# VectorE's order of preparatory work in a fused layer norm, attention and FFN kernel

### What is the reference?

```python
xn = layernorm(x)                                   # x: 8 x 1024 x 256
# attention: 16 heads of 16, q = k = v = xn by heads, causal
w = softmax(mask(q @ k.T / sqrt(16)))
attn = w @ v
# FFN with weights that differ by batch: HID = 1024
lt = xn[:, 1:17]; even = lt[:, ::2]; odd = lt[:, 1::2]
m1 = (even[:, :4, :, None] * odd[:, :4, None, :]).reshape(B, 1024, 256)
m2 = (even[:, 4:, :, None] * odd[:, 4:, None, :]).reshape(B, 256, 1024)
h = gelu(xn @ (W1 + scale * m1).T + b1)
ffn = h @ (W2 + scale * m2).T + b2
out = x + attn + ffn
```

### Which lines change?

It changes VectorE's program alone. In the numbers of pairs: the second half of turn_xn moves from pair 6 to 5, scale_odd and W1's addition from 9 to 7, the two pair splits from 10 and 11 to 9 and 9, xt's split from 13 to 11 (behind the burst and its gelu splits), W1's split from 14 to 13, and W2's additions from 15 and 16 to 14 and 15. In pair 17 the split of W2's first half goes ahead of the evacuation of attention's output instead of behind it.

```diff
-LN_STATS, LN_RSTD, LN_APPLY, TURN_XN, SPLIT_PAIR, ADD_B2 = 1, 3, (3, 4), (4, 6), (10, 11), (7, 7)
-SCALE_ODD, ADD_M1, SPLIT_XT, SPLIT_M1, ADD_M2, COPY_V, SPLIT_M2 = 9, 9, 13, 14, (15, 16), 16, (17, 0)
+LN_STATS, LN_RSTD, LN_APPLY, TURN_XN, SPLIT_PAIR, ADD_B2 = 1, 3, (3, 4), (4, 5), (9, 9), (7, 7)
+SCALE_ODD, ADD_M1, SPLIT_XT, SPLIT_M1, ADD_M2, COPY_V, SPLIT_M2 = 7, 7, 11, 13, (14, 15), 16, (17, 0)
@@ in VectorE's loop over the pairs @@
+                    if p == SPLIT_M2[0] and more:
+                        dve.wait_ge(w2_half_free, b + 1)
+                        split_m2(0)
                     if b == 0 and p == 1:
                         dve.wait_ge(acc_in[0], 16 * QUARTERS)
                     if b == 0 and p == FIRST_B2:
                         for t in range(DT):
                             add_b2(0, t)
                     if p not in bursts(b) and not end:
                         evac_slots()
-                    if p == SPLIT_M2[0] and more:
-                        dve.wait_ge(w2_half_free, b + 1)
-                        split_m2(0)
                     for what, *arg in behind(b, p):
```

### What does the profiler show before the change?

How to read it: one execution, slowest core, us unless ns; L and a number is a source line. 1 busy time by engine, 2 the same in 40 slices (tenths; PEclk the granted TensorE clock), 3 DMA queues, 4 the chain that set the end, 5 groups by cost and what they waited for, 6 DMA issues and landing times.

```text
span 836.9 us, 17829 instructions
## 1 busy us (share of the span) xinstructions
PE 802.0 (96%) x6952; PEld 414.8 (50%) x6952; DVE 677.5 (81%) x1436; ACT 690.5 (83%) x748; POOL 247.7 (30%) x532
## 2 busy tenths in 40 slices
PE   3899999999999999999999999999999999999996
PEld 2534545545454554545445454454544555454453
DVE  6998999868998689877998689995899868973353
ACT  3798888888878897888878888788887888878884
POOL 2233143232422333133331324323143232422321
PEclk9999999999999999999999999999999999999999
DMA  6897665883759655696548865596566873712202
GB/s 220 198 218 155 158 183 170 140 184 113 183 152 200 117 172 119 174 194 145 159 103 197 171 160 151 136 167 164 141 181 171 141 168 119 193 27 51 64 1 38
DMA packets 248434, 123.41 MB, mean 147 GB/s; under 512 B 198504, under 2 KB 215456, under 8 KB 247456
## 3 DMA queue, kind: packets, MB, share of 16 engines
q1 hardware_dynamic: 245872, 121.07, 61.2%
q10 hardware_dynamic: 2480, 1.22, 0.5%
HBM read 81.30 MB, written 40.95 MB: 146 GB/s over the span
## 4 chain that ended last, share of the span: by engine, by line
PE 71%; DVE 25%; DMA 2%; issue 1%; ACT 1%; SPq 0%; DVEq 0%
PE o_ps L589 22%; PE work L610 20%; PE work L632 15%; PE scores L569 12%; DVE w_lo L776 4%; DVE w_first L812 3%; DVE xt_lo L776 3%; DVE xt_w L812 2%; DVE w_hi L773 2%; DMA xn<-x 2%; DVE o_sb L847 2%; DVE o_sb L851 1%; DVE acc L854 1%; DVE xt_hi L773 1%; DVE v_ones L784 1%
## 5 line engine op out<-in xcount | busy, mean ns | idle before, releaser
L482 ACT ACTIVATE probs<-scores 128x1024 f32<-128x1024 f32 x576 | 558.1, 1024 | 99.2 <-PE scores L569 99.1
L474 POOL TENSOR_SCALAR_AFFINE_SELECT probs<-probs 128x256 f32<-128x256 f32 x512 | 242.0, 492 | 566.9 <-ACT probs L482 563.3
L589 PE MATMUL o_ps<-probs,v_ones 128*17 128x512 f32 (+3 forms) x3072 | 282.9, 488 | 0.0
L569 PE MATMUL scores<-q_stack,k_stack 64*128 64x512 f16 (+3 forms) x1536 | 183.6, 328 | 1.3 <-ACT probs L482 1.1
L569 PEld LDWEIGHTS scores<-q_stack,k_stack 64*128 64x128 f16 x1536 | 58.8, 93 | 172.9 <-ACT probs L482 117.7
L589 PEld LDWEIGHTS o_ps<-probs,v_ones 128*17 128x17 f32 x3072 | 71.6, 97 | 133.4 <-issue 124.0
L610 PE MATMUL work<-xt_hi,w_hi 128*128 128x512 f32 x256 | 106.8, 417 | 13.4 <-DVE o_sb L861 10.4
L632 PE MATMUL work<-g_hi,w_hi 64*128 64x512 f32 x512 | 109.0, 422 | 0.0
L847 DVE STREAM_TRANSPOSE o_sb<-o_ps 128x512 f32<-128x512 f32 x64 | 45.6, 712 | 75.7 <-PE o_ps L589 75.1
L632 PE MATMUL work<-g_hi,w_lo 64*128 64x512 f32 x512 | 106.2, 411 | 0.0
L632 PE MATMUL work<-g_lo,w_hi 64*128 64x512 f32 x512 | 104.5, 405 | 0.0
(11 more groups left out here) (73 smaller groups left out, 609.4 us busy)
## 6 DMA issues: line engine op xcount, KB each, us to landing
q_dram<-xt_pair SPq DMA_DIRECT2D x31, 512.0 KB, 4.6
q_stack<-q_dram SPq DMA_DIRECT2D x62, 256.0 KB, 4.1
k_stack<-k_dram SPq DMA_DIRECT2D x124, 128.0 KB, 4.0
w<-w1t SPq DMA_DIRECT2D x8, 1024.0 KB, 7.8
k_dram<-xt_pair SPq DMA_DIRECT2D x16, 512.0 KB, 3.1
acc<-x SPq DMA_DIRECT2D x32, 256.0 KB, 6.2
out<-acc SPq DMA_DIRECT2D x126, 64.0 KB, 2.3
xn<-x SPq DMA_DIRECT2D x30, 256.0 KB, 4.2
```

Of the source, the lines that this page charges most:

```text
L474: pool.affine_select(out=blk, in_=blk, compare_op=ALU.is_ge, fill=0.0, base=0, pattern=[[0, 2], [1, P]], channel_multiplier=-1).then_inc(m ...
L482: act.activation(probs[:, slot % RING, 2 * half:2 * half + 2, :].rearrange("p h q -> p (h q)"), scores[:, half, :], ACT.Exp, scale=EXP_SCA ...
L569: last = pe.matmul(scores[:, half, h * BANK + at:h * BANK + at + n], k_stack[rows, g % 2, half, kb * P:(kb + 1) * P], q_stack[rows, g % 2, ...
L589: last = pe.matmul(o_ps[VW * j:VW * j + VC, half, q0 % BANK:q0 % BANK + n], v_ones[:, kb, heads_of(g).start + 2 * j, :], probs[:, slot % R ...
```

### How fast was the old version?

| | |
|---|---|
| median of 3 runs | 836.98 us |
| profiled execution | 838.62 us, span 836.9 us |
| PE busy | 802.0 us (96%) |
| PEld busy | 414.8 us (50%) |
| DVE busy | 677.5 us (81%) |
| ACT busy | 690.5 us (83%) |
| POOL busy | 247.7 us (30%) |
| granted TensorE clock | 0.998 of full speed |
| chain that ended last | PE 71%, DVE 25%, DMA 2%, issue 1%, ACT 1% |

### Faster or slower?

The kernel now needs 2.9% more time.

The changed kernel took 860.29 us (median of 4 runs, 859.68 to 864.8) against 837.02 us: 1.0286 times as long, 95% interval 1.0249 to 1.0323. It is 23 us slower, where 12 us faster was forecast. The profiled execution took 864.8 us, its span is 863.1 us, and its mean granted clock is 0.977, against 0.998 before. It is the slowest of the four; the other three lie within 0.7 us of each other, at clocks of 0.981 to 0.983. What follows is read from it, so its parts add up to about 4.5 us more than the median's.

A forecast was written before the change was run, and what follows sets the result against it. TensorE was taken to bound the kernel, busy 802.0 of 836.9 us. 837.0 less 10.4 us at batch ends and 1.6 us behind gelu copies gave 825.0 us, range 822.5 to 830.5 us.

The forecast's parts named there:

- the addition goes into the 4.64 us of idle time: Before 378.19 us on VectorE: W1's addition (3.26 us) fits its idle time, leaving 1.4 us to spare.
- The rival: xt lands 4.4 us after VectorE asks in pair 7; 3.0 us lost per batch, 21 us in all, 846 us; chance 0.05.
- The boundary step: At batch ends VectorE reaches the boundary transpose 2.8 us earlier, so TensorE's wait of up to 1.5 us vanishes: 10.4 us gained.
- the 2.4 us behind copies to gelu: TensorE's wait on gelu copies: x's load comes 2.8 us earlier, TensorE 1.5 us earlier, taking away say 1.6 us.

### Why was the prediction wrong?

**The main cause.** scale_odd, moved to pair 7, reads xt, the transposed activations of the next batch, which come back from DRAM by a store and a reload. It waits there for the reload, and pair 8's evacuation and add_ffn stand behind it in VectorE's order. VectorE waited 31.3 us there in 7 batches, TensorE stood 25.2 us in pair 9 for the bank that add_ffn empties, and its matmuls took 13.1 us more in sum. With VectorE's order as changed and only this wait taken out (scale_odd reading old rows) the kernel took 833.65 us instead of 860.29; with only the second transposes, scale_odd and W1's addition moved in the old kernel it took 862.23 us. Of the 25.2 us, 4.4 are not owed to the wait: in batch 0 that much stayed when it was taken out.

**The step that failed: "the addition goes into the 4.64 us of idle time".** VectorE was idle for 4.64 us ahead of pair 8's evacuation at 378.19 us, and the prediction took this as room for any work. The idle time was free of work, but the operation that was put into it needed data that wasn't there. In the kernel before, the reload's 16 issues ran from 371.63 us for 11.0 us, and the eighth, the last that scale_odd needs, stood here:

```profile
376.57 0.64 SPq L370 DMA_DIRECT2D xt_w<-xt_dram  x1
```

At the median of 2.7 us from issue to landing it landed near 379.3 us, by this estimate, where VectorE would ask at about 373.6. With 3.6 us for scale_odd and the addition, 2.0 us for the evacuation and 0.7 us for the transpose, the bank would be free near 385.6, against TensorE at 383.3: some 2.3 us of stall in each of 7 batches, an estimate to be had from the old trace before the change. With the addition and the transposes moved alone, the stalls of the six batches behind batch 0 were 2.4 to 2.7 us. The forecast put nothing in the sum for it.

**The move of the transposes to pair 5 didn't bring xt forward as one pair would.** Their buffer is that of the first transposes, so VectorE now waits for that store to land (21.0 us in 7 waits, none before). The reload started 12.5 us ahead of the moment when TensorE was ready in pair 9 (279.70 against 292.17), where it had been 11.7 us (371.63 against 383.3): 0.8 us sooner, not one pair's 4.6 us. And the issues were slower in that batch, 8.2 us from the first to the eighth against 4.9 us before (371.63 to 376.57).

**The rival was named, with a chance of 0.05.** A reload of xt that lands 4.4 us after VectorE asks, and 3.0 us of stall per batch, was the prediction's strongest way to the slower side. Measured were 31.3 / 7 = 4.5 us and 25.2 / 7 = 3.6 us; without batch 0, whose 6.8 us are for the most part VectorE's own work, the stalls are 3.1 us in the mean. So its mechanism was right. That its size was near is luck, as the 4.4 us was assumed and not worked out. Its chance was wrong: the trace had the issue and the landing time, and neither was read. Its total of 846 us left out the clock.

**The clock was in no term.** Directly behind a stall the granted clock was 0.50 (1.2 GHz) where before it stayed at 1.00, and the W1 products took 0.63 instead of 0.40 us. In the 4 us behind each of the seven stalls it was 0.50 to 0.62. The Trainium skill (TensorE: Matmul & The Clock Gate, "What's actually happening") says that the throttled state is the default and activity releases it; the trace agrees, with 0.50 behind the stall and 1.00 some 8 us later. The extra 13.1 us of busy time is put down to the clock: the matmuls are the same 6952, and the W1 products, which stand right behind the stalls, make up 9 us of it (316.4 against 307.3 us in the three groups of them, line 610). It isn't in proportion to the stalls: with the addition and the transposes alone moved in the old kernel, 21.3 us of stalls in pair 9 came with only 3.2 us of it, and the clock was low behind two of the seven stalls (0.50 and 0.67) and 1.00 behind the others. Why a stall of 2.1 us lowered it in one kernel and one of 2.7 us not in the other stays open. The profiled execution, with a clock of 0.977, is the slowest of the four, so in the other three, at 0.981 to 0.983, this part is likely smaller.

**What was right.** The boundary step held in direction and size. TensorE's wait at the ends of batches (10.4 us) vanished, as did most of the 2.4 us behind copies to gelu (0.9 left): VectorE empties the bank 0.9 to 1.4 us before TensorE wants it, where it had been 1.5 us behind, so it comes 2.3 to 2.9 us earlier, where 2.8 was forecast; with the wait for xt taken out it is 1.1 to 1.4 us ahead of TensorE. The sum in idle time closes: 34.9 - 10.4 - 1.5 + 25.2 = 48.2, against 48.0 measured. But with the wait for xt gone the kernel was only 3.4 us faster (833.65 against 837.07 us beside it) and not 12: in batch 0 VectorE's work alone keeps a stall of 4.4 us, and the busy time is 1.5 us above that of before (803.5 against 802.0). That is 5.9 of the 8.6 us that are missing. Another 1.6 us is in the comparison: the two spans are 5.0 us apart (836.9 and 831.9), since the profiled execution before (838.62 us) was 1.6 us longer than its median. About 1 us wasn't located.

**What the two other places for the addition showed.** With the rest of the change kept and the addition behind add_ffn in pair 8, TensorE stood 0.4 us for add_ffn and 11.8 us for copies to gelu (838.75 us in all); in pair 9 behind both pair splits it stood 18.2 us for them (856.52 us). So pairing the two splits in pair 9 isn't free: it needs the addition out of the way, and pair 7 is where it is out of the way but xt isn't there yet. With the first half of xt's reload issued ahead of the second store, VectorE's wait for xt halved (31.3 to 15.6 us) and the kernel took 840.76 us.

### What carries over to other kernels?

Idle time of an engine is room only for work whose inputs have landed. Before an operation is moved earlier, take the issue times and the landing of its load from the old trace and add all that stands behind it in program order up to what the busiest engine waits for. When the busiest engine is TensorE, a stall can cost more than its length, since the clock may fall behind it: here from 3.2 us on 21 us of stalls to 13.1 us on 25 us. And moving the producer earlier helps only if its own buffer is free by then.

### What did the runs show of the hardware?

Two things had not been expected. In the changed kernel SyncE needed 8.2 us from the first to the eighth issue of 64 KB transfers in one batch, with single issues of 1.51 and 3.20 us among those of 0.64, and the eighth landed 2.4 us after its issue began. So most of the time until xt was there lay in the issues and not in the data: in the second half of the 3.20 us issue (284.7 to 286.5 us) the DMA engines were busy for only 0.07 of the time and moved 21 GB/s. What held that issue up isn't shown.

The other is the clock. Stalls of TensorE in otherwise dense stretches lowered the granted clock in the 4 us behind them to 0.50 to 0.62 in all seven batches of the changed kernel, the shortest of these stalls being 2.1 us long. With the addition in pair 9 behind both pair splits, stalls of 2.0 us on copies to gelu did the same (0.57 to 0.58). In the old kernel with only the addition and the transposes moved, five of seven stalls, of 2.4 to 2.7 us, left the clock at 1.00. So here the length of a stall alone did not tell whether the clock fell.
